# SiLU in one ScalarE instruction, and another order of TensorE's work, in the first phase of a vision-transformer kernel

## The diff under test

Four things change in phase A. ScalarE computes SiLU of the latent, of the output gate and of the FFN's `up` half itself, and VectorE's three kinds of multiplication for it fall away, as do the halves in the weights. On TensorE, the transposes of the FFN's input move from the end of a step to behind the next step's embedding (and ScalarE's copy of them to the head of its body). Both chunks' scores come ahead of the projections, the second behind the latent. The down projection moves ahead of the transposes of q and k, which come last. On ScalarE, the fourth FFN slice's activation moves ahead of the Exps. VectorE's order is otherwise kept. The diff, cut to its core:

```diff
@@ PE body @@
                     last.then_inc(tok_done, 1)
                 if s3:
+                    pe.wait_ge(xf_ready, s3[0])
+                    if s1:
+                        pe.wait_ge(xt_copied, s1[0])
+                    transpose4(xt_p, xf).then_inc(xft_done, 1)
+                if s2:
+                    pe.wait_ge(qkt_copied, s2[0] * 4)
+                    reuse(pe, hn_ready, s2[0], 2)
+                    all_scores(*s2, 0)
+                if s3:
                     pe.wait_ge(xft_copied, s3[0])
...
                     last.then_inc(lat_done, 1)
                 if s2:
-                    pe.wait_ge(qkt_copied, s2[0] * 4)
-                    reuse(pe, hn_ready, s2[0], 2)
-                    all_scores(*s2, 0)
+                    all_scores(*s2, 1)
                 if s1:
                     pe.wait_ge(lat_ready, s1[0])
                     project(0)
                 if s2:
-                    all_scores(*s2, 1)
...
                     transpose4(xt_p, xn).then_inc(xt_done, 1)
+                if s3:
+                    n, p = s3
+                    pe.wait_ge(gated_ready, n * GJ)
+                    for c in range(C):
+                        for j in range(GJ):
+                            last = pe.matmul(down_p[:, c, :], gated[:, j, c * FC:(c + 1) * FC], w_down[:, j, :],
+                                             start=(j == 0), stop=(j == GJ - 1))
+                    last.then_inc(down_done, 1)
+                if s3 and early:
+
+                    pe.wait_ge(quant.counted, s3[0])
+                    if s2:
+                        pe.wait_ge(attn_ready, s2[0])
+                    pe.matmul(sum_p, quant.ones[:], quant.counts[:], start=True, stop=True).then_inc(quant.summed, 1)
                 if s1:
                     n, p = s1
                     pe.wait_ge(act_read, n * 2)
-                    pe.wait_ge(gate_ready, n * 2)
                     for c in range(C):
                         pe.wait_ge(inner_ready, (n - 1) * 2 + c + 1)
...
                             last.then_inc(qkt_done, 1)
-                if s3 and early:
...
-                if s3:
...
-                if s2:
-                    n, p = s2
-                    pe.wait_ge(xf_ready, n)
-                    if s0:
-                        pe.wait_ge(xt_copied, s0[0])
-                    transpose4(xt_p, xf).then_inc(xft_done, 1)
@@ ScalarE @@
-            nc.scalar.mul(w_lat[:], w_lat[:], 0.5).then_inc(prep_a, 1)
-            nc.scalar.mul(w_down[:], w_down[:], 0.5).then_inc(prep_a, 1)
...
-            def tanh_up(n, j):
+            def silu_up(n, j):
                 act.wait_ge(gu_done, (n - 1) * GJ + j + 1)
-                nc.scalar.activation(up_tanh[:, j, :], gu_p[j % 2][:, 0:N2], ACT.Tanh, scale=0.5)\
-                    .then_inc(gu_tanhed, 1)
+                reuse(act, gated_ready, (n - 1) * GJ + j + 1, GJ)
+                nc.scalar.activation(up_silu[:, j, :], gu_p[j % 2][:, 0:N2], ACT.Silu).then_inc(silu_ready, 1)
...
             def body(s0, s1, s2, s3):
+                if s3:
+                    act.wait_ge(xft_done, s3[0])
+                    nc.scalar.copy(xf_t[:], xt_p).then_inc(xft_copied, 1)
                 if s1:
                     n, p = s1
                     act.wait_ge(lat_done, n)
-                    nc.scalar.activation(lat_tanh[:], lat_p, ACT.Tanh, scale=0.5).then_inc(lat_tanhed, 1)
+                    nc.scalar.activation(lat[:], lat_p, ACT.Silu).then_inc(lat_ready, 1)
...
-                        nc.scalar.activation(gate_tanh[:, c, :], vg_p[c][:, D:2 * D], ACT.Tanh, scale=0.5)
+                        if c == 0:
+                            reuse(act, attn_ready, n)
+                        nc.scalar.activation(out_gate[:, p, c, :], vg_p[c][:, D:2 * D], ACT.Silu)
...
                 if s3:
-                    tanh_up(s3[0], 2)
+                    silu_up(s3[0], 2)
+                if s3:
+                    silu_up(s3[0], 3)
                 if s1:
 
                     n, p = s1
                     for c in range(C):
                         act.wait_ge(rope_ready, (n - 1) * 2 + c + 1)
                         nc.scalar.activation(qk_e[:, c], qk_x[:, c], ACT.Exp, bias=minus_one[:, 0:1]).then_inc(exp_ready, 1)
-                if s3:
-                    tanh_up(s3[0], 3)
...
-                if s2:
-                    act.wait_ge(xft_done, s2[0])
-                    nc.scalar.copy(xf_t[:], xt_p).then_inc(xft_copied, 1)
@@ VectorE @@
             def gated_ffn(n, j):
 
-                dve.wait_ge(gu_tanhed, (n - 1) * GJ + j + 1)
-                stt(up_silu[:, j, :], up_tanh[:, j, :], 1.0, gu_p[j % 2][:, 0:N2], ALU.add, ALU.mult)\
-                    .then_inc(silu_ready, 1)
                 dve.wait_ge(silu_ready, (n - 1) * GJ + j + 1)
...
-                if s1:
-
-                    n, p = s1
-                    dve.wait_ge(lat_tanhed, n)
-                    stt(lat[:], lat_tanh[:], 1.0, lat_p, ALU.add, ALU.mult).then_inc(lat_ready, 1)
...
-                        if step < C:
-
-                            dve.wait_ge(act_read, (n - 1) * 2 + step + 1)
-                            stt(out_gate[:, p, step, :], gate_tanh[:, step, :], 1.0, vg_p[step][:, D:2 * D],
-                                ALU.add, ALU.mult).then_inc(gate_ready, 1)
                         steps_v.wait(dve)
                         link(stt(r, half, 1.5, r, ALU.add, ALU.mult))
                     for c in range(C):
+                        dve.wait_ge(act_read, (n - 1) * 2 + c + 1)
...
                     dve.wait_ge(or_ready, n)
+                    dve.wait_ge(act_read, n * 2)
```

More of the change, by code:

```diff
@@ L266, in phase_a @@
         xn_t = sb("xn_t", [KP, KT, N2])
-        lat_tanh = sb("lat_tanh", [LAT, N2])
         lat = sb("lat", [LAT, N2])
@@ L279, in phase_a @@
         reso = sb("reso", [FC, C, H, 4])
-        gate_tanh = sb("gate_tanh", [FC, C, D])
         out_gate = sb("out_gate", [FC, 2, C, D])
@@ L302, in phase_a @@
         xf_t = sb("xf_t", [KP, KT, N2])
-        up_tanh = sb("up_tanh", [128, GJ, N2])
         up_silu = sb("up_silu", [128, GJ, N2])
@@ L337, in phase_a @@
         lat_done = s("latent_projected")
-        lat_tanhed = s("latent_tanh")
         lat_ready = s("latent_ready")
@@ L344, in phase_a @@
         qkn_ready = s("qk_normed")
-        gate_ready = s("out_gate_ready")
         qkc_ready = s("qk_cos_part")
@@ L376, in phase_a @@
         gu_done = s("gate_up_done")
-        gu_tanhed = s("up_tanh")
         silu_ready = s("up_silu")
@@ L625, in body @@
                             last.then_inc(qkt_done, 1)
-                if s3 and early:
-                    pe.wait_ge(quant.counted, s3[0])
-                    if s2:
-                        pe.wait_ge(attn_ready, s2[0])
-                    pe.matmul(sum_p, quant.ones[:], quant.counts[:], start=True, stop=True).then_inc(quant.summed, 1)
-                if s3:
[L633 to L639, removed]
-                if s2:
-                    n, p = s2
-                    pe.wait_ge(xf_ready, n)
-                    if s0:
-                        pe.wait_ge(xt_copied, s0[0])
-                    transpose4(xt_p, xf).then_inc(xft_done, 1)
             pe.wait_ge(prepped, 2)
@@ L660, in _ @@
                     .then_inc(prep_a, 1)
-            nc.scalar.mul(w_lat[:], w_lat[:], 0.5).then_inc(prep_a, 1)
-            nc.scalar.mul(w_down[:], w_down[:], 0.5).then_inc(prep_a, 1)
-            act.wait_ge(prep_a, 6)
             nc.scalar.mul(half_temp[:], half_temp[:], 0.5).then_inc(prepped, 1)
-            def tanh_up(n, j):
+            def silu_up(n, j):
                 act.wait_ge(gu_done, (n - 1) * GJ + j + 1)
-                nc.scalar.activation(up_tanh[:, j, :], gu_p[j % 2][:, 0:N2], ACT.Tanh, scale=0.5)\
-                    .then_inc(gu_tanhed, 1)
+                reuse(act, gated_ready, (n - 1) * GJ + j + 1, GJ)
+                nc.scalar.activation(up_silu[:, j, :], gu_p[j % 2][:, 0:N2], ACT.Silu).then_inc(silu_ready, 1)
             def copy_sums(n, c):
@@ L692, in body @@
                 if s3:
-                    tanh_up(s3[0], 0)
+                    silu_up(s3[0], 0)
                 if s2:
@@ L696, in body @@
                 if s3:
-                    tanh_up(s3[0], 1)
+                    silu_up(s3[0], 1)
                 if s2:
@@ L926, in _ @@
                 prep(ts(w_comp[:, k, :], w_comp[:, k, :], col[:, 0, k:k + 1], None, ALU.mult))
-                prep(ts(w_proj[:, k, :], w_proj[:, k, :], col[:, 1, k:k + 1], 0.5 * D ** 0.5, ALU.mult, ALU.mult))
+                prep(ts(w_proj[:, k, :], w_proj[:, k, :], col[:, 1, k:k + 1], D ** 0.5, ALU.mult, ALU.mult))
                 prep(ts(w_gu[:, k].rearrange("p a b -> p (a b)"), w_gu[:, k].rearrange("p a b -> p (a b)"),
```

## The program it belongs to

```python
tokens = einsum('npd,hd->nph', patches, W) + b
x = layernorm(tokens)
latent = silu(rmsnorm(x) @ w_comp)
q, k, v = split(latent @ w_qkv)
q_f, k_f = elu(rope(rmsnorm(q))) + 1, elu(rope(rmsnorm(k))) + 1
...                                   # gate from sigmoids of latent @ w_reso
out = causal linear attention of q_f, k_f and the gated v, divided by den
attn_out = rmsnorm(out) @ w_proj * silu(latent @ w_outgate)
x = x + attn_out
xn = rmsnorm(x)
ffn_out = silu(xn @ w1) * (xn @ w2) @ w3
```

## Baseline

| | |
|---|---|
| time, median of 3 runs | 3296.11 us (3294.26 to 3297.84) |
| profiled execution | 3293.77 us, its span 3292.0 us |
| TensorE busy (PE), whole span | 3022.8 us (92%) |
| VectorE busy (DVE) | 2351.0 us (71%) |
| ScalarE busy (ACT) | 1374.6 us (42%) |
| GpSimd busy (POOL) | 1706.1 us (52%) |
| phase A from 30 to 1620 us: PE, DVE, ACT busy | 1515.9, 1200.7, 609.5 us of 1590 |
| granted TensorE clock, 400 to 1100 us | 0.99 |

### One profiled run, no edit

One profiled execution on the slowest core, in us unless ns is written; L12 is line 12 of the kernel. 1 busy time (PEld: TensorE's weight loads), 2 busy tenths in 40 slices (PEclk: granted clock), 3 DMA queues, 4 the chain that ended last, 5 costly groups with the idle time before them and its releaser, 6 DMA issues. The chain is left out here.

```text
span 3292.0 us, 82642 instructions
## 1 busy us (share of the span) xinstructions
PE 3022.8 (92%) x28436; PEld 2635.3 (80%) x28436; DVE 2351.0 (71%) x6748; ACT 1374.6 (42%) x3498; POOL 1706.1 (52%) x3514
## 2 busy tenths in 40 slices
PE   3999999999999999999959999977999999999996
PEld 3788888888888878788748888866888888888885
DVE  3778787878878776767647777755767677777775
ACT  1334343434343434334312222212656556655564
POOL 3555555555555555555437777744444444444444
PEclk8899999999999999999979999987999999999997
DMA  3111111111111111111012222121111111111110
GB/s 93 31 43 32 41 32 41 32 41 35 38 43 30 44 32 43 32 41 32 11 36 61 60 60 62 57 59 40 30 29 30 28 29 29 29 29 29 29 29 20
DMA packets 254845, 126.75 MB, mean 39 GB/s; under 512 B 139604, under 2 KB 253012, under 8 KB 254676
## 3 DMA queue, kind: packets, MB, share of 16 engines
q1 hardware_dynamic: 254772, 125.80, 15.3%
HBM read 90.26 MB, written 29.04 MB: 36 GB/s over the span
## 5 line engine op out<-in xcount | busy, mean ns | idle before, releaser
L475 PE MATMUL bank<-a_xf_t,a_w_gu 96*128 96x256 f32 x1568 | 378.1, 384 | 7.2 <-ACT a_xf_t L758 0.7
L475 PEld LDWEIGHTS bank<-a_xf_t,a_w_gu 96*128 96x128 f32 x1568 | 284.1, 191 | 51.2 <-DVE a_gated L953 18.6
L1380 ACT ACTIVATE b_gelu<-bank,b_b 128x256 f32<-128x256 f32 x294 | 112.5, 481 | 330.8 <-PE bank L1320 330.8
L529 PE MATMUL bank<-a_w_tok,a_pixels 128*128 128x192 f32 x1176 | 206.9, 334 | 34.4 <-DVE keep L939 33.2
L2198 DVE TENSOR_TENSOR c_v<-bank,c_b_v 64x192 f32<-64x192 f32 x196 | 69.7, 356 | 224.8 <-PE bank L1932 221.7
L529 PEld LDWEIGHTS bank<-a_w_tok,a_pixels 128*128 128x128 f32 x1176 | 195.7, 195 | 39.5 <-DVE keep L939 33.2
L999 DVE TENSOR_TENSOR a_scores<-bank,a_mask 128x384 f32<-128x384 f32 x392 | 190.6, 548 | 41.6 <-PE bank L487 41.5
L1345 PE MATMUL bank<-b_w_centred,b_gelu 128*128 128x193 f32 x1176 | 204.2, 330 | 3.6 <-DVE b_h_new L1550 3.6
L487 PEld LDWEIGHTS bank<-a_qk_t 16*128 16x128 f32 x2352 | 171.1, 187 | 44.4 <-DVE a_scores L999 25.6
L1345 PEld LDWEIGHTS bank<-b_w_centred,b_gelu 128*128 128x128 f32 x1176 | 194.6, 192 | 4.0 <-issue 3.6
L684 ACT ACTIVATE a_qk_sq<-bank 128x384 f32<-128x384 f32 x98 | 48.1, 491 | 344.2 <-PE bank L494 344.2
(11 more groups left out here) (323 smaller groups left out, 8189.0 us busy)
## 6 DMA issues: line engine op xcount, KB each, us to landing
residual<-a_h_new SPq DMA_DIRECT2D x49, 192.0 KB, 2.1
b_h_in<-residual SPq DMA_DIRECT2D x49, 192.0 KB, 2.4
b_h_res<-residual SPq DMA_DIRECT2D x49, 192.0 KB, 2.4
residual<-b_h_new SPq DMA_DIRECT2D x49, 192.0 KB, 2.2
c_h_in<-residual SPq DMA_DIRECT2D x196, 48.0 KB, 2.1
c_h_res<-residual SPq DMA_DIRECT2D x196, 48.0 KB, 2.1
out<-c_h_new SPq DMA_DIRECT2D x196, 48.0 KB, 1.9
a_pixels<-pixels SPq DMA_DIRECT2D x14, 588.0 KB, 4.6
```

The source lines that it names most:

```text
L475: last = pe.matmul(gu_p[j % 2][:, part * N2:(part + 1) * N2], w_gu[:, k, part, j * 128:(j + 1) * 128], xf_t[:, k, :], start=(k == 0), stop ...
L529: last = pe.matmul(tok_p[:, c, :], pixels[:, p, k, c * FC:(c + 1) * FC], w_tok[:, k, :], start=(k == 0), stop=(k == PIX_T - 1))
L1380: nc.scalar.activation(gelu[:, p, j, :], up_p[j], ACT.Gelu_apprx_tanh, bias=b1[:, j:j + 1]).then_inc(gelu_ready, 1)
```

## Forecast, written ahead of the run

TensorE was taken to bound phase A (1515.9 of 1590 us busy). Per step, -0.75 us (`a_o` pause) and +2.2 us (new pause) gave about +1.4 us, +67 us over some 48 steps: 3362 us, range 3300 to 3405.

## Measured

Run time went up by 4.8%.

| | before | after |
|---|---|---|
| time, median of 6 runs each | 3294.61 us (3291.11 to 3297.84) | 3453.3 us (3426.56 to 3472.97) |
| ratio after / before | | 1.0475, 95% interval 1.0429 to 1.0521 |
| last `a_h_new` of phase A starts at | 1672.4 us | 1830.3 us |
| TensorE busy, from 34 us to the end of phase A | 1561.6 us | 1640.9 us |
| TensorE idle in the same stretch | 77.4 us | 156.1 us |

The kernel became slower by about 158 us, and all of it is in phase A, whose last result comes 157.9 us later. It divides into two halves: 78.7 us more in which TensorE stands still, and 79.3 us more in which it is busy with the same matmuls (11,921 records before, 11,922 after).

A forecast was written before the change was run, and what follows sets the result against it.

The forecast's parts named there:

- the main cause: Phase A, down projection: Exp behind the fourth Silu and a table load delays `a_gated`; new pause of 2.1 to 2.3 us a step.
- The failed step: Phase A, TensorE: embedding and projections keep their TensorE work; only pauses were summed, about +1.4 us a step.
- the wait for `a_o`: Phase A, TensorE's recurrent pause for VectorE's normalised output, 42.9 us in 45 times; to shrink by 0.75 us a step.
- The gates' products amid the Newton steps: VectorE before `a_o`: their removal, with the 0.41 us multiply for the first FFN slice, takes away about 0.7 us.
- Its terms, -0.75 and +2.2 us: Phase A, per step: shorter `a_o` pause plus new down-projection pause, given as about +1.4 us, +67 us over some 48 steps.
- the first load, ahead of the latent: ScalarE, ahead of each step's first Silu: load of 1283 ns behind TensorE's second scores (1.92 us), nearly free.
- the embedding hides the late FFN transposes: TensorE, phase A: the FFN transposes, moved behind the embedding, are hidden by it; no cost given.
- the moves on TensorE: Phase A: the moves alone save little, for their copies were already hidden; no size given.
- The rival: Shared table or load in a pause before the fourth Silu: pause about 0.9 us or less, near 3285 us; faster 0.14.

## Looking back

### Why the prediction was wrong

The forecast was slower, 3362 us, with a range of 3300 to 3405 us. It is slower, but 3453.3 us: the main cause was foreseen, and half of its cost was not.

**The main cause was foreseen and is shown.** Silu and Exp share no table on ScalarE, so each step has two table loads of 1283 ns. The Exp now stands behind the fourth Silu and behind such a load. VectorE waits for the Exp with `a_qk_f`, and the fourth FFN product `a_gated` stands behind that; TensorE's down projection needs this product. The forecast was a pause of 2.1 to 2.3 us in some 48 steps; it was 99.7 us in 48 times, 2.08 us each. With that product moved ahead of `a_qk_f` on VectorE, and nothing else, the changed kernel took 3286.9 us, 0.998 of before: the whole loss hangs on this wait. With Tanh in Silu's place (which computes another function, at the same shapes) the loads went and 64 us with them (3389.23 us), with 0.69 us of the pause left. So the load makes two thirds of the pause. The third that is left goes with the new places of the Exp (behind the fourth Silu) and of the down projection (ahead of the transposes of q and k), which no run parted. The Trainium skill ("ScalarE: Activation LUTs", section "Table sets: the hidden batching unit") advises to batch activations by set, not by function. The trace agrees: Exp between Silus costs 98 loads, two in each of 49 steps. The same page (section "What ACT_TABLE_LOAD costs") puts a switch at about 2.66 us, load and drain; here the Exp starts 1.30 us after the load does (839.83 and 841.13), so the measured 1.28 us is the price.

**The failed step: the clock was no term of the sum.** The forecast held that embedding and projections keep their TensorE work, and added up pauses alone. For these it came out not far off: some 67 us more of idle time, and 78.7 us were measured. But the work took longer. The same matmuls were busy for 79.3 us more in phase A, 75.5 us of it in the scores, the two projections and the state sums. TensorE's granted clock drops there to 0.50, the lower of its two levels (1.2 GHz), for 7 or 10 us at a time in 17 of some 38 steps between 200 and 1600 us; over that stretch it was 0.94, and 0.99 before. With scores and FFN transposes put back in the old order and the pause unchanged (99.7 us), TensorE's busy time fell by 68.6 us, the clock was 0.98 and the kernel took 3382.04 us: 78 us more idle time than before, and 11 us more busy time. With the pause gone and the new order kept, the clock was 0.97 and the busy time again 11 us above before. So pause and new order together cost 79 us of clock, and each alone some 11 us. The Trainium skill ("TensorE: Matmul & The Clock Gate", Part 1) says that the gate follows how busy TensorE has been recently; the trace agrees in so far as a pause of 2.09 us lies some 12 us ahead of the fall. But it holds stretches of 200 us at 1.00 with the same pauses and the same order, and with Tanh in Silu's place a pause of 0.69 us went with a clock of 0.93. Nor is any short pause enough: with the pause for `a_gated` gone, TensorE still waited 0.79 us a step for `a_o`, at 0.97. What decides it within a step stays open: scores and FFN transposes were moved together, the length of a step changed with every edit, and no run parts these.

**A mis-sized term: the wait for `a_o`.** TensorE's wait for VectorE's normalised output `a_o` was to shrink by 0.75 us a step, 36 us; it fell from 43.5 to 31.8 us, 0.24 us a step. From the state to `a_o` VectorE took 10.27 us in a step before (799.87 to 810.14) and 10.00 us after (863.79 to 873.79); the medians of all steps from 200 to 1600 us are 10.27 and 9.98 us. The product of 0.41 us went, but the next group, `a_qk_s`, now overlaps GpSimd's `a_qk_c` for longer, and takes longer: four times 539 ns a step before, four times 620 ns after, 0.32 us more.

```profile
L1065 DVE TENSOR_TENSOR a_qk_s<-a_qk_n,a_rows_in 128x192 f32<-128x192 f32 x196 | 94.1, 539 | 0.0
```

```profile
L1045 DVE TENSOR_TENSOR a_qk_s<-a_qk_n,a_rows_in 128x192 f32<-128x192 f32 x196 | 110.2, 620 | 0.0
```

In the timeline after:

```profile
870.38 2.40 POOL L804 TENSOR_TENSOR a_qk_c<-a_qk_n,a_rows_in 128x192 f32<-128x192 f32 x4 [1.22 <-DVE a_qk_n L1033]
...
871.00 2.26 DVE L1045 TENSOR_TENSOR a_qk_s<-a_qk_n,a_rows_in 128x192 f32<-128x192 f32 x4
```

Before, the same `a_qk_s` started 1.08 us behind `a_qk_c`, not 0.62 us, and took 1.94 us, not 2.26 us. That the overlap is what slows it is inferred from these times; no run took GpSimd's work away. The gates' products amid the Newton steps (VectorE's iteration for an inverse root, in which it waits on itself) were worth little: from the first product of the state to `a_qk_n` it took 6.08 us before and 5.95 us after, 0.13 us less where the forecast counted some 0.3 us.

**A slip in the sum.** Its terms, -0.75 and +2.2 us, make 1.45 us a step, 70 us in 48 steps; it went on with 67 us. That changes nothing above.

**Right:** that the first load, ahead of the latent, would be hidden (TensorE waited 0.5 us in all for the latent), and that the embedding hides the late FFN transposes. The forecast called the moves on TensorE worth little for themselves, and there it was off: with the product first, putting these transposes and the scores back in the old places costs 88 us (3374.81 us), as TensorE then waits 80.9 us for `a_xf`. The rival was that Silu and Exp share a table, or that the load falls into a pause, and the kernel ends near 3285 us. It did not occur, and going by the run with Tanh it would not have given that time either: without loads the pause was 0.69 us (the rival had 0.9 us or less), yet the kernel took 3389.23 us, as the clock stayed low. The way to about 3285 us was another, the order of two instructions on VectorE.

### What to carry to other kernels

When an activation needs another table, ask what stands behind it in the order of each engine that waits for it, not only who needs its result: here one product, long since computable, stood behind the Exp's consumer, and the kernel was 5% slower. Moving it hid the load and gave all of that back. When a forecast opens a new recurrent pause on a TensorE that is otherwise full, give the clock a term of its own, bounded by the same matmuls' durations at the lower level, and see whether the work behind the pause changes its order as well. And try the parts of a change in pairs: the new order on TensorE was worth 88 us where the product had been moved, cost 71 us where it had not, and in the kernel before made it 8% slower.

### What the runs showed of the hardware that was not expected

- The granted clock fell to 0.50 (1.2 GHz) for about 7 us in stretches where TensorE was busy throughout, some 12 us behind a pause of 2.09 us. Two projection matmuls of 432 columns took 1.81 us there, and 0.94 us later in the same step. With the old order of the scores and FFN transposes the same pause left a clock of 0.98.
- The falls come in runs of steps: the kernel after ran at 1.00 from 1000 to 1200 us and at 0.88 from 1400 to 1600 us, with the same order of work and the same pause of 2.1 us a step.
- The same kernel varied from 3426.56 to 3472.97 us, following its mean clock from 0.940 to 0.926, while the kernel before stayed within 3291.11 to 3297.84 us.
- Four VectorE products of 128x192 took 1.94 us before and 2.26 us after, where they overlapped longer with GpSimd's products on the same tiles; the mean of one over the whole phase went from 539 to 620 ns.
